# Six numerator places, a longer lag and seven weight places for the first batch, under a new written order of steps

## The chip, the cores and the metric

The kernel runs on one core of a Trainium2 chip. The metric is device time in microseconds, the median of several executions. "Before" and "after" are two versions of one program that compute the same outputs. TensorE is named PE in the profile, VectorE DVE, ScalarE ACT, GpSimd POOL and SyncE SP.

## What the kernel computes

The input is four sequences (batches) of 1024 tokens with 128 features, all in 32-bit floats. Each batch passes through two transformer layers of different kinds. After every block the residual is added and the sum is normalised.

```
L0 attention: x + global latent attention (16 heads of 8, causal, latent 32)
              then x + local attention (16 heads, window 32)
L0 FFN:       8 experts, the best 2 of each token; hidden 512, gelu
L1 attention: linear attention, phi(q) (sum k v^T) / (z q), width 64
L1 FFN:       2 layers, each: token shift, 8 heads of 64, window 64,
              rotary with xpos; then shift, norm, gated gelu MLP (341)
```

For the global attention one sequence needs, per head, `softmax(mask(q k^T / sqrt(8))) v` over 1024 by 1024 positions. For the experts each token goes through `gelu(x W1[e] + b1[e]) W2[e] + b2[e]` for its two experts, and the results are weighted and added.

## The kernel before

**Three streams.** For each batch the work is cut into labelled steps of three streams: F (front, the two L0 attentions, 155 steps a batch), M (middle, experts and linear attention, 67 steps) and B (back, the two last layers, 211 steps). The string `RUNS` is an order written out by hand: `F156 M2 F1 ...` means 156 steps of F, then two of M, and so on, 1732 in all. Every engine's program is a set of generators that `interleave` drives through this one order, so each engine issues its share of a step when the order comes to that step. Nothing is chosen at run time: an engine waits at a semaphore until its operands are there, and whatever is behind it on that engine waits too. F of a batch must end before its M, and M before its B. So the order begins with F of batch 0 alone, goes on with M of batch 0 beside F of batch 1, then B of batch 0 beside the rest of F and M of the next batch, and ends with 212 steps of B alone.

**Places in PSUM.** `plan` walks the same order and gives every step its PSUM slot, the one least recently used. Score products take slots of two banks (D). Until B begins there are three of these, so scores run at most three units ahead of the numerators.

**Global attention.** It is done in two halves of 512 queries. A unit is (g, kc, jp): a head group g of 4, a block kc of 128 keys and a head pair jp. A unit has two score products (line 893), one Exp on ScalarE that writes the numerators into a place of `P` (line 1380), and, for the blocks on the diagonal (all four blocks of half 0, the last four of half 1), a multiplication by the triangle `tri` on GpSimd (line 2249). Two units make a pair; `values` then adds the pair's eight value products (line 845). A diagonal pair's value products wait for its masks, the others for the Exps. `global_units` issues the value products of a pair behind the scores of the next pair, a lag of one. `P` has four places (`PRING`), two pairs: an Exp waits until the pair that had its place has had its value products (`pair_done`). On diagonal blocks a unit has 512, 384, 256 and 128 queries, so half 0 has 32 masks and half 1 has 32.

**Experts.** Tokens are sorted by expert into 23 slots of 128 rows (`SLOTS`), so 12 pairs (`PAIRS`). GpSimd scatters the rows to DRAM by 16 indirect DMAs (line 2274), SP loads them back, TensorE turns them. For pair i there are first products `h` (line 1069), Gelu on ScalarE (line 1493), second products `eo` (line 1080), and a copy on VectorE (line 1939). The weights of one slot are one DMA of 514 KB into a place of `W12`; there are four (`WRING`), two of them in the tensors `W12_0` and `W12_1` (`W` in the profile) and two in the middle arena. SP loads the first four slots at step `slots`, and the two slots of pair i + 2 once `eo` of pair i has been computed. Exp and Gelu are in different tables of ScalarE, and a change from one to the other loads a table.

**Memory of the last layers.** The back arena holds the buffers of stream B (`fkT`, `U`, `GL` and others) and, before B begins, raw tables at its start.

## Time and profile before

| | us |
|---|---|
| median of 3 runs | 2119.18 |
| lowest and highest run | 2110.17, 2125.24 |
| the profiled execution | 2124.15 |
| its span | 2122.3 |
| mean granted clock of TensorE | 0.866 |

The profiled execution is 4.97 us above the median. The clock is a share of 2.4 GHz; a stretch at 0.50 ran at 1.2 GHz throughout. Busy times are a union of an engine's instructions; an instruction that was issued and is held by its operand counts as idle before it.

### The profile page before, as it was taken

To read this page: it belongs to the slowest core of one execution; us is meant where nothing else is said; L and a number is where in the kernel's file an instruction comes from. 1 tells how busy PE (TensorE), PEld (TensorE's weight loads), DVE (VectorE), ACT (ScalarE), POOL (GpSimd) and SP (SyncE) were. 2 spreads that over 40 slices of the span, in tenths; PEclk is the share of its full clock that TensorE was granted. 3 is DMA by queue.
4 is the path that set the end of the run, shared out by engine and by line. 5 is a ranking of instruction groups with operands and counts; after the bars stand their busy time and mean duration, and the time that the engine had idled before them with its cause. 6 is when DMAs were issued, how large, how long until landed. Compare 5 with 4: busy or idle time off the path is not lost.

```text
span 2122.3 us, 37408 instructions
## 1 busy us (share of the span) xinstructions
PE 1676.8 (79%) x13911; PEld 1088.1 (51%) x13911; DVE 1106.5 (52%) x2039; ACT 1225.7 (58%) x2809; POOL 781.3 (37%) x654
## 2 busy tenths in 40 slices
PE   3865377697896899889787888889797795788786
PEld 2214355343565666553464766544574673556563
DVE  4114600055875644665768444664865343565573
ACT  3663156354663788648664786479554673256562
POOL 2430312234533345336415246255406233153450
PEclk7786677777897999989998998899998998789997
DMA  5000123201111333001002342010003341010110
GB/s 148 1 1 1 54 91 99 79 6 55 34 31 60 89 112 104 23 17 38 21 9 76 103 136 73 2 28 24 16 7 102 119 128 39 5 43 24 29 26 11
DMA packets 64215, 109.54 MB, mean 52 GB/s; under 512 B 12464, under 2 KB 37284, under 8 KB 63908
## 3 DMA queue, kind: packets, MB, share of 16 engines
q1 hardware_dynamic: 58339, 98.23, 15.9%
q0 software_dynamic: 4096, 8.40, 1.3%
q8 instruction: 113, 1.85, 0.4%
q10 hardware_dynamic: 1600, 0.52, 0.1%
q14 instruction: 67, 0.54, 0.1%
HBM read 74.40 MB, written 15.93 MB: 43 GB/s over the span
## 4 chain that ended last, share of the span: by engine, by line
PE 47%; DVE 18%; ACT 13%; issue 9%; POOL 5%; DMA 4%; another core or an unknown queue 2%; SPq 1%; ACTq 0%; DVEq 0%; POOLq 0%
PE PX L845 5%; PE PX L1069 4%; PE PX L1237 4%; PE PX L1257 3%; PE PX L1170 3%; PE PX L1080 3%; ACT back_arena L1545 3%; ACT front_arena L1380 3%; PE PX L893 2%; PE PX L1191 2%; POOL front_arena L2249 2%; DMA middle_arena<-in_W 2%; ACT middle_arena L1493 2%; PE PX L1293 2%
## 5 line engine op out<-in xcount | busy, mean ns | idle before, releaser
L1380 ACT ACTIVATE front_arena<-PX 128x1024 f32<-128x1024 f32 (+3 forms) x384 | 294.5, 821 | 121.2 <-PE PX L893 106.7
L2249 POOL TENSOR_TENSOR front_arena<-front_arena,tri 128x256 f32<-128x256 f32 x256 | 196.0, 781 | 406.8 <-ACT front_arena L1380 406.0
L2312 POOL TENSOR_TENSOR back_arena<-back_arena 128x512 f32<-128x512 f32 x128 | 190.0, 1489 | 375.8 <-DVE back_arena L2108 375.7
L1237 PE MATMUL PX<-wqkv,hT 128*128 128x512 f32 x384 | 218.8, 663 | 27.7 <-ACT back_arena L1545 16.4
L845 PE MATMUL PX<-front_arena 128*32 128x512 f32 (+3 forms) x1536 | 192.7, 576 | 52.8 <-POOL front_arena L2249 36.4
L1545 ACT ACTIVATE back_arena<-PX,fnm 128x128 f32<-128x128 f32 x512 | 181.3, 374 | 85.0 <-DVE fnm L2115 84.6
L2317 POOL TENSOR_TENSOR fy<-fm,minus_half 128x16 f32<-128x16 f32 x64 | 191.8, 2996 | 56.5 <-DVE fm L2131 54.7
L2115 DVE TENSOR_REDUCE fnm<-PX 128x4 f32<-128x512 f32 x128 | 88.3, 690 | 150.3 <-PE PX L1257 133.8
L1257 PE MATMUL PX<-back_arena 64*64 64x128 f32 x2048 | 143.4, 280 | 0.2 <-ACT back_arena L1583 0.2
L893 PE MATMUL PX<-front_arena 32*128 32x512 f16 (+3 forms) x768 | 122.9, 367 | 26.2 <-ACT middle_arena L1493 10.4
L1939 DVE COPY middle_arena<-PX 128x256 f32<-128x256 f32 (+1 forms) x48 | 19.8, 413 | 234.1 <-PE PX L1080 234.1
L1257 PEld LDWEIGHTS PX<-back_arena 64*64 64x64 f32 x2048 | 111.9, 136 | 53.7 <-issue 51.7
L1170 PE MATMUL PX<-xTb,w 128*128 128x512 f32 (+1 forms) x192 | 113.5, 725 | 20.0 <-ACT back_arena L1571 11.2
L2105 DVE TENSOR_TENSOR back_arena<-PX,xpos 128x512 f32<-128x512 f32 x128 | 88.0, 688 | 73.6 <-ACT back_arena L1554 69.1
L893 PEld LDWEIGHTS PX<-front_arena 32*128 32x128 f16 x768 | 29.5, 94 | 167.1 <-issue 110.3
L1545 ACT ACTIVATION_READ_ACCUMULATOR back_arena<-PX,fnm 128x1 f32 x512 | 109.1, 213 | 0.0
L1293 PE MATMUL PX<-ident,back_arena 128*128 128x128 f32 x512 | 78.3, 286 | 34.0 <-DVE back_arena L2142 27.2
L1284 PE MATMUL PX<-ident,back_arena 128*128 128x128 f32 x512 | 82.5, 298 | 27.0 <-DVE back_arena L2122 13.2
L1237 PEld LDWEIGHTS PX<-wqkv,hT 128*128 128x128 f32 x384 | 64.2, 203 | 74.3 <-issue 47.9
L2122 DVE TENSOR_TENSOR back_arena<-back_arena,fy 128x1024 f32<-128x1024 f32 x64 | 80.6, 1259 | 36.6 <-POOL fy L2317 35.0
L1293 PEld LDWEIGHTS PX<-ident,back_arena 128*128 128x128 f32 x512 | 59.4, 146 | 71.1 <-issue 55.8
L2142 DVE TENSOR_TENSOR back_arena<-back_arena,frd 128x512 f32<-128x512 f32 x128 | 94.6, 739 | 1.9 <-DVE front_arena L1829 0.2
(294 smaller groups left out, 3500.6 us busy)
## 6 DMA issues: line engine op xcount, KB each, us to landing
W<-in_W SPq DMA_DIRECT2D x48, 514.0 KB
middle_arena<-in_W SPq DMA_DIRECT2D x44, 514.0 KB
back_arena<-back_arena SPq DMA_DIRECT2D x128, 128.0 KB, 2.3
xpos<-x_tables SPq DMA_DIRECT2D x64, 128.0 KB, 2.2
y_rows<-middle_arena SPq DMA_DIRECT2D x20, 256.0 KB, 5.5
...
```

The costliest lines, as they stand in the source:

```text
L845: ins = pe.matmul(o[32 * ct:32 * ct + 32, 512 - n:512], Vaug[:, kc, 2 * (g // 2) + r, :], pb[:, r, 0:n], start=(kc == 0), stop=(kc == kcs ...
L893: ins = pe.matmul(p[:, r, 0:n], KT[rows, c:c + 128], QT[rows, 2 * (g % 2) + jp, q0:q0 + n], start=True, stop=True)
L1170: pe.matmul(p[0:m, :], w1[:, l, o + c0:o + c0 + m], xTb[:, :], start=True, stop=True).then_inc(filled(b, "f" + n, l, h, c), 1)
L1237: pe.matmul(p, hT[:, 128 * i:128 * i + 128], wqkv[:, l, c:c + 512], start=True, stop=True).then_inc(filled(b, "f" + n, l, i), 1)
L1257: ins = pe.matmul(p[ww, 128 * c:128 * c + 128].rearrange("p (a b) -> p a b", a=2), fqT[rr, c, ww], keys, start=False, stop=True, skip_grou ...
L1293: ins = pe.transpose(p[:, 128 * c:128 * c + 128], fP[:, 4 * r + c, :], ident[:, :])
L1380: act.activation(pb[:, :, 0:n], p[:, :, 0:n], ACT.Exp, scale=INV_SQRT_HD).then_inc(freed(b, "S", half, g, kc, jp), 1)
L1545: ins = act.activation(fP[:, h, :], p[:, c:c + 128], ACT.Exp, bias=fnm[:, h:h + 1], accum_out=fden[:, h:h + 1])
L2142: dve.tensor_tensor(fP[:, ws], fP[:, ws], frd[:, ws].unsqueeze(2).to_broadcast([128, 4, 128]), ALU.mult).then_inc(sg("softmax"), 1)
L2249: pool.tensor_tensor(pb, pb, tri[:, :].unsqueeze(1).to_broadcast([128, 2, 128]), ALU.mult).then_inc(sg("masked"), 1)
L2312: pool.tensor_tensor(T1[k % 2][:, hs, :], T1[k % 2][:, hs, :], T2[:, hs, :], ALU.add).then_inc(sg("rot"), 1)
L2317: pool.tensor_tensor(fy[:, :], fm[:, :], minus_half[:, :], ALU.pow).then_inc(sg("inverse"), 1)
```

## The change

It gives batch 0 alone other resources, and it replaces the order of steps.

- Batch 0 has six places for numerators instead of four: `P`, the first two thirds of `U`, and the two `GL` buffers taken as one. The Exp, the mask and the value products all take their place from `numerator_places(b)`.
- In batch 0, `global_units` issues the value products two pairs behind the scores; at the end of a half, `pv_last` issues the two that are left. Batches 1 to 3 keep a lag of one and four places.
- Batch 0 has seven places for expert weights instead of four; the three others lie in the back arena behind the raw tables and ahead of `fkT`. SP loads seven slots at step `slots`, and after `eo` of pair i the slots 2i + 7 and 2i + 8. Batches 1 to 3 keep four. `weights_in` counts the loads that each place has had.
- `RUNS` is another order of the same 1732 steps. The first 162 places and the last 212 are the same. In the expert stage of batch 0, 22 instead of 29 steps of F stand between `h` 0 and the last `eo`; the first step of B stands 10 places earlier. From the start of M of batch 1 on, a step stands about 1.2 places from where it was on average, at most 16.

The first and last lines of the two orders stand here, and the rest of the diff in full.

```diff
--- before.py
+++ after.py
@@ -299,38 +299,37 @@
 
 
 RUNS = """
-F156 M2 F1 M1 F1 M2 F1 M4 F2 M1 F2 M1 F2 M1 F4 M5 F1 M1 F2 M1 F1 M2 F2 M3
-F4 M4 F5 M2 F8 M3 F4 M2 F1 M2 F3 M5 F1 M2 F1 M1 F1 M1 F1 M1 F6 M3 F5 M2
-F2 M1 F3 M1 F5 M1 F5 M1 F2 M1 F2 M1 F1 M1 F3 M1 F2 M1 F1 M1 F3 M1 F4 M1
-F2 M2 F10 M1 F11 B2 F1 B2 F2 B2 F3 B4 F1 B4 F1 B1 F1 B1 F2 B3 F1 B1 F1 B7
-F1 B2 F1 B9 F1 B7 F1 B4 F1 B3 F1 B1 F2 B2 F1 B1 F1 B1 F2 B2 F2 B1 F1 B1
-F1 B2 F1 B1 F1 B2 F3 B4 F1 B4 F1 B2 F1 B4 F1 B2 F1 B1 M1 F1 B1 M2 B1 M1
...
-B1 M1 B2 M2 B1 M3 B5 M1 B1 M1 B1 M1 B2 M1 B1 M1 B2 M4 B2 M1 B1 M3 B2 M2
-B1 M1 B212
+F156 M2 F1 M1 F1 M1 F1 M3 F1 M1 F1 M2 F3 M1 F1 M4 F3 M1 F2 M1 F4 M1 F1 M3
+F1 M4 F2 M1 F3 M4 F12 M5 F2 M2 F2 M7 F5 M1 F2 M1 F4 M2 F2 M1 F2 M1 F1 M1
+F2 M2 F7 M1 F1 M1 F4 M1 F6 M1 F1 M1 F1 M1 F3 M1 F2 M1 F1 M1 F3 M1 F6 M2
+F3 M1 F1 M1 F7 B1 F11 B1 F2 B4 F3 B4 F1 B2 F1 B3 F1 B2 F3 B3 F1 B9 F1 B1
+F1 B9 F1 B6 F1 B4 F1 B4 F2 B1 F1 B1 F1 B1 F2 B1 F1 B2 F1 B1 F1 B2 F1 B1
+F1 B1 F2 B2 F3 B3 F1 B6 F1 B1 F1 B3 F1 B3 F1 B1 M1 F1 M1 B1 M1 B1 M1 B1
...
+M2 B5 M4 B1 M1 B7 M2 B1 M2 B3 M2 B2 M1 B1 M1 B1 M1 B1 M1 B1 M1 B1 M2 B1
+M1 B1 M2 B2 M1 B1 M3 B1 M1 B212
 """
 
 
@@ -549,9 +548,11 @@
         fPT = carve(ba, [128, 8, 128])
         fOT = carve(ba, [128, 4, 512])
         fqT = carve(ba, [128, 4, 128])
+        fkT_at = ba[1]
         fkT = carve(ba, [128, 4, 2, 2, 64])
         U = carve(ba, [128, 3, 512])
-        GL = [carve(ba, [128, 512]) for i in range(2)]
+        GL_both = carve(ba, [128, 1024])
+        GL = [GL_both[:, 512 * i:512 * i + 512] for i in range(2)]
 
         PX = ctx.enter_context(nc.psum_tensor("PX0", [128, 4096], F32))
 
@@ -631,6 +632,21 @@
                          ("w1", [128, DEPTH, 2 * HID]), ("qs", [128, DEPTH, 2, DH]), ("xp", [128, NT, 2, 2, DH]),
                          ("win", [128, 2, 128]), ("xq", [128, DEPTH, NT, 2, 2, DH])):
             raw[n] = carve(ba, shape)
+
+        more_w = [carve(ba, [128, ROW]) for _ in range(3)]
+        assert ba[1] * 4 <= fkT_at * 4
+        more_p = [U[:, 0:2, :].rearrange("p a b -> p (a b)"), GL_both]
+
+        def weight_places(b):
+            return W12 + (more_w if b == 0 else [])
+
+        def weights_in(b, j):
+
+            n = len(weight_places(b))
+            return j % n, sum(len(range(j % n, SLOTS, len(weight_places(q)))) for q in range(b) if j % n < len(weight_places(q))) + j // n + 1
+
+        def numerator_places(b):
+            return P + (more_p if b == 0 else [])
 
         first, second = [], []
 
@@ -711,10 +727,11 @@
                         for T in range(4):
                             sp.dma_start(Xv[b % XRING][32 * u:32 * u + 32, T], src[u, :, T]).then_inc(sg(f"x_in{b % XRING}"), 16)
 
-                def load_experts(i):
-                    for j in range(2 * i, min(2 * i + 2, SLOTS)):
+                def load_experts(b, js):
+                    for j in js:
                         e = sp.value_load(expert[0:1, j:j + 1], min_val=0, max_val=E - 1)
-                        sp.dma_start(W12[j % WRING], A["W12"][bass.ds(e, 1)].rearrange("o p n -> (o p) n")).then_inc(sg(f"w_in{j % WRING}"), 16)
+                        k = weights_in(b, j)[0]
+                        sp.dma_start(weight_places(b)[k], A["W12"][bass.ds(e, 1)].rearrange("o p n -> (o p) n")).then_inc(sg(f"w_in{k}"), 16)
 
                 x_slots, y_slots = (r.rearrange("(p t) d -> p t d", t=SLOTS) for r in (x_rows, y_rows))
 
@@ -738,17 +755,17 @@
                     for b in range(B):
                         yield middle_at(b, "slots")
                         sp.wait_ge(sg("experts"), b + 1)
-                        for i in range(WRING // 2):
-                            load_experts(i)
+                        ahead = len(weight_places(b))
+                        load_experts(b, range(ahead))
                         yield middle_at(b, "sT", 0)
                         sp.wait_ge(sg("x_rows"), 256 * (b + 1))
                         for i in range(2):
                             sp.dma_start(xs[:, 8 * i:8 * i + 8, :], x_slots[:, 8 * i:8 * i + 8, :]).then_inc(sg(f"xs_in{i}"), 16)
                         for i in range(PAIRS):
                             yield middle_at(b, "eo", i)
-                            if i + WRING // 2 < PAIRS:
+                            if 2 * i + ahead < SLOTS:
                                 read(sp, b, "eo", i)
-                                load_experts(i + WRING // 2)
+                                load_experts(b, range(2 * i + ahead, min(2 * i + ahead + 2, SLOTS)))
                             if i % 2:
                                 is_free(sp, b, "eo", i)
                                 j = 2 * i - 2
@@ -833,6 +850,7 @@
                     if kc == 0:
                         fill(pe, b, "O", half, g)
                     o = slot(b, "O", half, g)
+                    places = numerator_places(b)
                     if kc >= 4 * half:
                         pe.wait_ge(sg("masked"), masked_before(b, half, g, kc, 1) + 1)
                     else:
@@ -840,7 +858,7 @@
                         is_free(pe, b, "S", half, g, kc, 1)
                     for r in range(2):
                         for jp in range(2):
-                            pb = P[(2 * pair + jp) % PRING].rearrange("p (j n) -> p j n", j=2)
+                            pb = places[(2 * pair + jp) % len(places)].rearrange("p (j n) -> p j n", j=2)
                             ct = 2 * r + jp
                             ins = pe.matmul(o[32 * ct:32 * ct + 32, 512 - n:512], Vaug[:, kc, 2 * (g // 2) + r, :],
                                             pb[:, r, 0:n], start=(kc == 0), stop=(kc == kcs - 1), skip_group_check=True)
@@ -875,7 +893,7 @@
 
                 def global_units(b, half):
 
-                    lag = None
+                    lag, behind = [], 2 if b == 0 else 1
                     for n_, (g, kc, jp) in enumerate(attention_units(half)):
                         pair = (16 * half) + n_ // 2
                         yield front_at(b, "S", half, g, kc, jp)
@@ -894,11 +912,12 @@
                                             start=True, stop=True)
                         ins.then_inc(filled(b, "S", half, g, kc, jp), 1)
                         if jp == 1:
-                            if lag is not None:
-                                values(b, half, *lag)
-                            lag = (g, kc, pair)
+                            if len(lag) == behind:
+                                values(b, half, *lag.pop(0))
+                            lag.append((g, kc, pair))
                     yield front_at(b, "pv_last", half)
-                    values(b, half, *lag)
+                    for late in lag:
+                        values(b, half, *late)
 
                 def merged(*parts):
 
@@ -1063,10 +1082,10 @@
                         p = fill(pe, b, "h", i).rearrange("p (a c n) -> p a c n", a=2, c=HC)
                         is_free(pe, b, "sT", i // 4)
                         for j in range(2 * i, min(2 * i + 2, SLOTS)):
-                            loads = (SLOTS - j % WRING + WRING - 1) // WRING
-                            pe.wait_ge(sg(f"w_in{j % WRING}"), 16 * (loads * b + j // WRING + 1))
+                            k, loads = weights_in(b, j)
+                            pe.wait_ge(sg(f"w_in{k}"), 16 * loads)
                             for c in range(HC):
-                                ins = pe.matmul(p[:, j % 2, c, :], W12[j % WRING][:, 128 * c:128 * c + 128],
+                                ins = pe.matmul(p[:, j % 2, c, :], weight_places(b)[k][:, 128 * c:128 * c + 128],
                                                 xsT[j // 8 % 2][:, 128 * (j % 8):128 * (j % 8) + 128], start=True, stop=True)
                         ins.then_inc(filled(b, "h", i), 1)
 
@@ -1078,7 +1097,7 @@
                         for j in range(2 * i, min(2 * i + 2, SLOTS)):
                             for c in range(HC):
                                 ins = pe.matmul(p[:, 128 * (j % 2):128 * (j % 2) + 128], hbuf[i % 2][:, j % 2, c, :],
-                                                W12[j % WRING][:, HF + 128 * c:HF + 128 * c + 128], start=(c == 0), stop=(c == HC - 1))
+                                                weight_places(b)[weights_in(b, j)[0]][:, HF + 128 * c:HF + 128 * c + 128], start=(c == 0), stop=(c == HC - 1))
                         ins.then_inc(filled(b, "eo", i), 1)
 
                 def experts(b):
@@ -1373,10 +1392,11 @@
                         k = 32 * half + n_
                         n = min(512, 512 - 128 * (kc - 4 * half))
                         p = read(act, b, "S", half, g, kc, jp).rearrange("p (j n) -> p j n", j=2)
-                        if k >= PRING:
-
-                            act.wait_ge(*pair_done(b, (k - PRING) // 2))
-                        pb = P[k % PRING].rearrange("p (j n) -> p j n", j=2)
+                        places = numerator_places(b)
+                        if k >= len(places):
+
+                            act.wait_ge(*pair_done(b, (k - len(places)) // 2))
+                        pb = places[k % len(places)].rearrange("p (j n) -> p j n", j=2)
                         act.activation(pb[:, :, 0:n], p[:, :, 0:n], ACT.Exp, scale=INV_SQRT_HD).then_inc(freed(b, "S", half, g, kc, jp), 1)
 
                 def local_numerators(b, half):
@@ -1491,7 +1511,7 @@
                         for j in range(2 * i, min(2 * i + 2, SLOTS)):
                             for c in range(HC):
                                 ins = act.activation(hbuf[i % 2][:, j % 2, c, :], p[:, j % 2, c, :], ACT.Gelu_apprx_tanh,
-                                                     bias=W12[j % WRING][:, HF + HC * 128 + c:HF + HC * 128 + c + 1])
+                                                     bias=weight_places(b)[weights_in(b, j)[0]][:, HF + HC * 128 + c:HF + HC * 128 + c + 1])
                         ins.then_inc(freed(b, "h", i), 1)
 
                 def to_hT(b, name, l, h):
@@ -2245,7 +2265,8 @@
                                 if kc >= 4 * half:
                                     yield front_at(b, "S", half, g, kc, jp)
                                     is_free(pool, b, "S", half, g, kc, jp)
-                                    pb = P[n_ % PRING].rearrange("p (j n) -> p j n", j=2)[:, :, 0:128]
+                                    places = numerator_places(b)
+                                    pb = places[(32 * half + n_) % len(places)].rearrange("p (j n) -> p j n", j=2)[:, :, 0:128]
                                     pool.tensor_tensor(pb, pb, tri[:, :].unsqueeze(1).to_broadcast([128, 2, 128]),
                                                        ALU.mult).then_inc(sg("masked"), 1)
                         yield front_at(b, "nrm", 1)
```

## Rows read from the trace of the kernel before

**Rows 1.** The page's parts 1 and 2: span, TensorE, granted clock.

```profile
span 2122.3 us, 37408 instructions
PE 1676.8 (79%) x13911; PEld 1088.1 (51%) x13911; DVE 1106.5 (52%) x2039; ACT 1225.7 (58%) x2809; POOL 781.3 (37%) x654
PEclk7786677777897999989998998899998998789997
```

**Rows 2.** Windows by stage: stretch, length, busy time of each engine, clock, DMA.

```profile
43.00:79.70 36.70, 28.97 (x198) 5.79 (x198) 2.98 (x9) 20.38 (x33) 22.71 (x32) 0.59 0.00 1
79.70:147.30 67.60, 54.06 (x411) 13.31 (x408) 5.84 (x21) 50.85 (x65) 22.54 (x32) 0.87 0.00 1
147.30:278.00 130.70, 65.08 (x597) 52.15 (x596) 69.92 (x158) 33.55 (x41) 27.04 (x25) 0.65 0.10 33
278.00:403.00 125.00, 87.10 (x555) 67.26 (x555) 7.45 (x20) 70.23 (x144) 21.79 (x31) 0.75 0.30 95
403.00:510.00 107.00, 89.80 (x595) 36.34 (x594) 47.96 (x100) 58.30 (x75) 45.99 (x52) 0.76 0.12 36
510.00:1760.00 1250.00, 1064.47 (x9411) 719.72 (x9409) 748.72 (x1355) 816.13 (x1961) 512.17 (x395) 0.92 0.20 58
```

**Rows 3.** Waits, 43 to 147 us: who waited for whom, total, times, longest.

```profile
ACT front_arena L1380 <- PE PX L893: 30.9, 25, 2.8
PEld PX L845 <- POOL front_arena L2249: 21.6, 24, 1.6
PE PX L845 <- POOL front_arena L2249: 16.3, 22, 1.4
```

**Rows 4.** Timeline, one pass over a head group: start, length, instruction, idle before it.

```profile
104.25 7.05 ACT L1380 ACTIVATE front_arena<-PX 128x1024 f32<-128x1024 f32 x8
...
112.07 1.80 ACT L1380 ACTIVATE front_arena<-PX 128x512 f32<-128x512 f32 x4 [0.77 <-PE PX L893]
...
114.20 0.64 PE L845 MATMUL PX<-front_arena 128*32 128x256 f32 x8 [0.98 <-POOL front_arena L2249]
...
115.20 7.44 ACT L1380 ACTIVATE front_arena<-PX 128x1024 f32<-128x1024 f32 x8 [1.33 <-PE PX L893]
```

**Rows 5.** Windows of 5 us, in which the granted clock rises.

```profile
80.00:85.00 5.00, 3.91 (x20) 0.67 (x22) 0.14 (x1) 4.17 (x5) 0.00 (x0) 0.52 0.00 0
85.00:90.00 5.00, 5.00 (x24) 1.90 (x20) 1.23 (x6) 2.21 (x4) 0.00 (x0) 0.50 0.00 0
90.00:95.00 5.00, 4.51 (x36) 1.73 (x28) 1.23 (x6) 3.63 (x6) 1.42 (x2) 0.96 0.01 2
```

**Rows 6.** Timeline, an expert pair: loads issued, then its first products and activations.

```profile
310.88 1.43 SPq L717 DMA_DIRECT2D W<-in_W  x2
314.49 3.62 PEld L1069 LDWEIGHTS PX<-middle_arena,W 128*128 128x128 f32 x16 [4.53 <-issue]
314.52 3.89 PE L1069 MATMUL PX<-middle_arena,W 128*128 128x128 f32 x16 [4.37 <-DMA W<-in_W]
...
318.51 2.17 ACT L1493 ACTIVATE middle_arena<-PX,W 128x128 f32<-128x128 f32 x8 [7.16 <-PE PX L1069]
...
342.44 2.21 PE L1069 MATMUL PX<-middle_arena,W 128*128 128x128 f32 x16
```

**Rows 7.** Waits in the expert stage of batch 0, 278 to 403 us.

```profile
PE PX L1069 <- DMA W<-in_W: 13.7, 4, 4.4
PE PX L845 <- POOL front_arena L2249: 7.8, 5, 2.4
PE PX L1069 <- DMA middle_arena<-in_W: 7.3, 4, 5.0
```

**Rows 8.** Groups by line in the same stretch: count, busy us, mean ns.

```profile
L1493 ACT ACT_TABLE_LOAD x9 | 11.5, 1283 | 24.8 <-PE PX L1069 24.8
L1380 ACT ACT_TABLE_LOAD x9 | 11.5, 1283 | 0.2
```

**Rows 9.** GpSimd's timeline: row scatters of batch 0 beside and after four weight loads.

```profile
251.07 1.62 POOL L2274 DMA_INDIRECT x_rows<-X,rows  x1 [0.30 <-issue]
253.00 0.95 POOL L2274 DMA_INDIRECT x_rows<-X,rows  x1 [0.30 <-issue]
```

More of the change, by code:

```diff
@@ L301 @@
 RUNS = """
-F156 M2 F1 M1 F1 M2 F1 M4 F2 M1 F2 M1 F2 M1 F4 M5 F1 M1 F2 M1 F1 M2 F2 M3
-F4 M4 F5 M2 F8 M3 F4 M2 F1 M2 F3 M5 F1 M2 F1 M1 F1 M1 F1 M1 F6 M3 F5 M2
-F2 M1 F3 M1 F5 M1 F5 M1 F2 M1 F2 M1 F1 M1 F3 M1 F2 M1 F1 M1 F3 M1 F4 M1
-F2 M2 F10 M1 F11 B2 F1 B2 F2 B2 F3 B4 F1 B4 F1 B1 F1 B1 F2 B3 F1 B1 F1 B7
-F1 B2 F1 B9 F1 B7 F1 B4 F1 B3 F1 B1 F2 B2 F1 B1 F1 B1 F2 B2 F2 B1 F1 B1
-F1 B2 F1 B1 F1 B2 F3 B4 F1 B4 F1 B2 F1 B4 F1 B2 F1 B1 M1 F1 B1 M2 B1 M1
-B1 M2 B2 M1 F1 M1 B3 M1 B1 M1 B4 M4 F1 M1 B1 F1 B1 F2 B1 F1 B2 M1 F1 M1
@@ L309 @@
-B1 F2 M1 B1 F1 M1 B1 M1 B1 F1 B1 M1 B1 F1 M1 B2 F1 B1 F1 B2 M1 B1 M1 B5
-F1 B1 F1 B2 M2 B4 F1 B2 M2 B2 F1 B2 F2 B3 F1 M2 B1 F1 B3 F1 B1 F2 B2 M2
-B1 M1 B2 F1 B2 F1 B1 F1 B1 M2 B2 F2 B2 F1 B2 F1 M2 B1 F2 B2 F2 B1 F1 M2
-B1 F1 B1 F1 B1 F1 B2 F1 M2 B2 F2 B1 M2 B1 M1 B1 F1 B1 F1 M1 B1 F1 B1 M1
-B4 M3 B1 F1 B3 F1 M2 B1 M1 B3 F1 B1 F1 M1 B3 F1 B3 M1 B2 F2 M1 F2 B2 M1
-B3 F1 M1 F1 M2 B1 M1 B2 F1 M1 B1 M2 F1 B1 F2 B2 M2 B2 M1 B3 M1 F3 B1 F3
-B3 F1 B1 F1 B2 F2 B2 F3 B1 F1 B1 F2 B2 F1 B2 F1 B1 F3 B1 F1 B1 F2 B2 F1
@@ L316 @@
-B1 F2 B2 F1 B1 F1 B1 F1 B1 F2 B1 F1 B1 F1 B5 F1 B2 F1 B1 F1 B1 F3 B1 F5
-B2 F1 B1 F2 B2 F2 B2 F4 B1 F3 B2 F1 B1 F1 B2 F1 B4 F1 B2 F2 B1 F2 B2 F1
-B1 F4 B2 F1 B1 F1 B2 F1 B1 F2 B2 F4 B2 F2 B1 F2 B1 F2 B3 F2 B1 F1 B3 F1
-B3 F1 B1 F2 B4 M1 F1 B1 F1 M1 B1 M1 F1 M1 B2 M1 B1 F1 B2 M2 F1 B1 F1 B1
-M1 B1 F2 M2 B2 F2 M1 B1 M1 B3 M1 F1 B1 M1 B1 M1 B4 M1 B8 M1 F1 M1 B1 M1
-F1 B2 M3 B3 F1 M2 B1 F1 B1 F1 M2 B3 F2 B2 M2 B2 F1 B1 F2 B2 M2 B4 F1 B1
-F1 B4 M3 B4 F1 B1 F2 B2 M2 B5 F1 B2 M2 B1 F2 B2 F1 M2 B7 F1 B1 M2 B3 M2
@@ L323 @@
-B1 F1 M1 B2 F2 B2 M1 B1 M1 F1 M1 B7 M2 B1 M1 B1 M2 F1 B4 M1 B5 M1 F2 M1
-F2 B1 M1 F2 B1 F1 B1 M3 B1 F1 M2 B1 M1 B1 M1 F2 B1 M1 F1 B3 M1 B4 M1 F1
-B1 F1 M1 F1 B2 F3 B2 F4 B3 F2 B1 F2 B1 F2 B1 F1 B1 F1 B2 F1 B1 F1 B1 F2
-B1 F4 B2 F3 B1 F1 B1 F2 B2 F3 B2 F2 B1 F1 B1 F1 B1 F1 B2 F2 B1 F1 B1 F1
-B1 F1 B1 F1 B1 F2 B1 F3 B1 F1 B1 F2 B1 F1 B2 F1 B1 F2 B1 F3 B2 F1 B2 F2
-B1 F1 B1 F1 B2 F1 B1 F1 B2 F1 B1 F1 B2 F3 B3 F3 B4 F1 B1 F3 B1 F8 B3 F2
-B1 F1 B1 F2 B2 F2 B2 F6 B2 F3 B2 F1 B6 F1 B3 F1 B1 F1 B1 F1 B4 M1 B1 M3
@@ new lines @@
+F1 B9 F1 B6 F1 B4 F1 B4 F2 B1 F1 B1 F1 B1 F2 B1 F1 B2 F1 B1 F1 B2 F1 B1
+F1 B1 F2 B2 F3 B3 F1 B6 F1 B1 F1 B3 F1 B3 F1 B1 M1 F1 M1 B1 M1 B1 M1 B1
+M3 B2 F1 M1 B1 M4 B2 M1 B1 M1 B1 F1 B1 M1 F1 B2 M1 B2 F3 B3 M1 B1 F2 B1
+M1 F1 B1 F2 B1 M2 B1 M1 B1 F1 B1 F1 B1 M1 B1 F1 B2 M1 B1 M1 B5 F1 B1 F1
+B2 M1 B1 M1 B3 F1 B2 M2 B2 F1 B2 F1 B1 M2 B2 F1 B2 F1 B1 F1 B1 F1 B1 F1
+B1 M1 F1 B2 M1 B1 M1 B1 F1 B2 F1 B1 F1 B1 M2 B1 F2 B2 F1 B1 F1 B2 M2 B1
+F2 B2 F2 B1 F1 M2 B1 F2 B2 F2 B2 M2 B2 F2 B1 M2 B1 M1 B1 F2 B1 F1 B3 F1
@@ new lines @@
+M1 B1 M1 B1 M2 B1 M2 F1 B5 F1 B1 M1 B3 M2 F1 B4 F1 B3 M1 B1 F2 B1 M1 F1
+M1 B3 F1 B1 F1 M1 F1 M2 B1 M1 B1 F1 M1 B1 M1 B1 M1 F1 B2 M1 F1 B2 M1 B2
+M1 B2 F1 M1 F3 B1 F4 B2 F1 B1 F1 B2 F1 B2 F2 B1 F3 B1 F1 B4 F2 B1 F1 B1
+F1 B1 F2 B2 F2 B2 F3 B1 F2 B1 F4 B2 F1 B2 F2 B4 F1 B1 F1 B3 F2 B1 F2 B1
+F1 B1 F2 B2 F1 B1 F2 B1 F1 B1 F1 B1 F3 B1 F4 B2 F1 B2 F1 B3 F1 B3 F1 B2
+F3 B4 F5 B1 F1 B1 F1 B1 F1 B2 F1 B1 F2 B1 F2 B1 F2 B2 F6 B4 F1 B2 F2 B2
+F1 B4 F1 B1 F2 B3 F1 M1 B1 F1 M1 F1 M2 B4 F1 M1 B3 M1 F1 B1 M2 F2 M1 B2
@@ new lines @@
+F2 M2 B1 F1 M1 B5 F1 M3 B5 F1 B1 M1 F1 B4 M1 B3 M1 B2 M1 B1 M1 B1 M1 B1
+F2 B2 M3 B4 M2 B1 F1 B1 F2 B1 M2 B3 F2 B1 F1 B1 M2 B3 F1 B2 F1 B3 M1 B1
+M1 B2 M1 B2 F2 B1 F1 B2 M2 B6 F1 B1 M2 B1 F2 B2 F1 M2 B6 F1 B2 M2 B3 M2
+B1 F2 B2 M1 F1 M1 B3 M1 B4 M2 B1 M1 B2 M2 B2 M1 B1 F2 B3 F1 B1 M1 B4 M1
+F2 M1 B1 F1 M1 B1 F3 B1 M3 B1 F4 B1 M2 B1 M1 F1 B2 M1 B2 M2 B1 M1 B3 F4
+M1 B2 F2 B1 F2 B5 F3 B1 F3 B1 F1 B1 F1 B3 F2 B2 F3 B3 F2 B2 F1 B1 F6 B1
+F1 B1 F1 B1 F1 B1 F2 B1 F1 B1 F1 B1 F1 B1 F5 B2 F3 B1 F1 B1 F3 B1 F1 B1
@@ L334 @@
+F2 B1 F1 B1 F1 B2 F2 B1 F1 B1 F1 B3 F1 B1 F1 B1 F2 B2 F2 B5 F1 B1 F2 B1
+F1 B2 F3 B2 F1 B1 F2 B2 F1 B2 F11 B3 F1 B1 F2 B3 F2 B1 F2 B2 F6 B2 F1 B1
+F2 B1 F1 B6 F1 B3 F2 B2 F1 B5 M4 B1 M1 B2 M4 B2 M1 B3 M1 B4 M1 B5 M3 B1
+M1 B11 M1 B4 M1 B1 M2 B1 M1 B6 M3 B6 M4 B8 M2 B8 M3 B5 M2 B7 M2 B5 M2 B7
+M2 B5 M4 B1 M1 B7 M2 B1 M2 B3 M2 B2 M1 B1 M1 B1 M1 B1 M1 B1 M1 B1 M2 B1
+M1 B1 M2 B2 M1 B1 M3 B1 M1 B212
 """
```

2 lines of the change are left out of this document (removed).

## Prediction

> **What bounds the kernel now.** I read the page first. TensorE is busy for 1676.8 of 2122.3 us, more than any other engine, and the clock granted to it is lowest in the first quarter of the span [rows 1]. Busy shares are averages over stages, so the second view is the table of windows by stage [rows 2]: half 0 of the first batch's global attention (43.0 to 79.7), half 1 (to 147.3), the local layer and routing (to 278), the experts of batch 0 (to 403), the rest of that middle (to 510), then all that runs with three streams (to 1760). The reader should see two things. In half 0 no engine is busy throughout: TensorE 28.97 of 36.70, GpSimd 22.71, ScalarE 20.38. In half 1 TensorE has 54.06 and ScalarE 50.85 of 67.60. So these stages are bound by waits between engines. Later, TensorE is busy for 1064.47 of 1250 us.
>
> Who waits for whom is the third view. From 43 to 147 us TensorE's value products waited 16.3 us for masks of GpSimd, their weight loads 21.6 us (overlapping the former), and ScalarE waited 30.9 us for scores [rows 3]. The timeline shows why: value products for pair k stand on TensorE ahead of the scores of pair k + 2, so a value product that waits 0.98 us for its mask holds up the scores, and ScalarE then idles 0.77 and 1.33 us in a pass over a head group [rows 4]. In the experts of batch 0, first products waited 13.7 and 7.3 us for weights [rows 7]. One such wait is seen whole: loads issued at 310.88 us, when the former second products had freed their places, and first products starting at 314.52 after 4.37 us of idle [rows 6].
>
> **The first batch's global attention.** No work is removed: each mask, Exp and product is still issued. What changes is that a value product comes one pair later, when its mask is done, and that an Exp has six places, so that the longer lag does not stop it.
>
> Half 0: the bounds come from [rows 2]. With the waits gone and the clock as it was, the stretch can't be shorter than TensorE's 28.97 us, a gain of 7.7; half of that is the low end, 4. If the clock doubles, TensorE is no longer the longest and the 32 masks on GpSimd are, 22.71 us plus some 3 at both ends: a gain of 11. I take 7, near the first, as the masks can be late by no more than two pairs.
>
> Half 1: ScalarE's own 50.85 us, with 2 us at the ends, would leave a gain of 15. Around the masked blocks of the pass that ends at 115.20, ScalarE idles 0.77 + 1.33 = 2.1 us [rows 4]; four such passes make 8.4. The first pass also holds the output projection of half 0 and ran mostly at half clock up to 90 us [rows 5]; I add 3 for it. That is 11, with 7 and 15 as ends: 7 if the first pass gains nothing.
>
> Here the clock matters, and the row comes first. From 85 to 90 us TensorE was busy for all of 5.00 us at a clock of 0.50, which is 1.2 GHz; in the next 5 us the clock was 0.96 [rows 5]. The Trainium skill, in "TensorE: Matmul & The Clock Gate", Part 1, says that the throttled clock is the default and that activity releases it. These rows agree with it; by that rule alone half 0 would gain its 11 rather than 7.
>
> At the end of each half two pairs instead of one are left for `pv_last`. Their masks are the ones that were waited for before; 0.64 us for a value group is the added length [rows 4], and it lies inside the ends that I left.
>
> **The experts of batch 0 and the rest of that middle.** With seven places the slots of pair i + 3 are loaded behind `eo` of pairs i and i - 1, one and a half pairs earlier than now. A load that TensorE waited 4.37 us for [rows 6] then has a pair's first products (2.21 to 3.89 us) and more in front of it. The gain is at most the waits, 13.7 + 7.3 = 21.0 us [rows 7]. The new order also changes between Exp and Gelu 11 times instead of 17 in this stage; now there are 18 table loads of 1283 ns [rows 8], so 6 times 1.28 = 7.7 us go from ScalarE. High end: 21.0 + 7.7 = 28.7. The low end comes from what is late next: the Gelu. Its eight activations take 2.17 us and a table 1.28, together 3.45, and where no front unit stands between, only the next first products, 2.21 us at the higher clock, cover it [rows 6, 8]. That exposes up to 1.24 us per pair, 13.6 over 11 pairs, and 21.0 - 13.6 leaves 7. I take 17: nearer the high end, since front units still stand in most of these places. The masks that front units of batch 1 waited for, 7.8 us [rows 7], stay, as its lag is one.
>
> Ten units of the front that used to run before the back's first step now run behind it. That moves work and removes none; the two orders have the same front and middle steps, and all but two of the back, behind them when the second token transposes of batch 1 come. I cost it at nothing: the work that is moved is TensorE work that runs there as here.
>
> SP issues three more loads ahead of the row loads, at 1.43 us for two [rows 6]: 2.1 us on a queue that then waits for the scatter anyway. The scatters themselves, 16 on GpSimd, are a chain ahead of the experts. One took 1.62 us beside the four loads and 0.95 after them [rows 9]. Three more loads lie beside about four more scatters: at most 4 times 0.67 = 2.7 us, at least nothing; I take 1, since most of the scatters beside the present loads were shorter than 1.62. The Trainium skill, in "Trainium Kernel Development and Optimization", Key Constraints, says that transfers of all queues run on the same 16 engines and interleave; by that the higher end would hold, and the sum would be 1.7 us lower.
>
> **The rest.** B of batch 0 starts earlier by the sum of these, and all later stages have no clock of their own: each waits for the one before. The new order there differs by 1.2 places on average. TensorE idles 1250 - 1064.47 = 185.5 us in that stretch [rows 2]; a fifteenth more or less of it is 12 us either way. I take 0, as nothing in the rows speaks for either sign.
>
> **The sum.** 7 + 11 + 17 - 1 = 34 us. Against the profiled execution, 2124.15, that is 2090; that one stood 4.97 us above the median, so the forecast is **2085 us**. The low ends give 4 + 7 + 7 - 2.7 - 12 = 3, the high ends 11 + 15 + 28.7 + 12 = 67.
>
> **The rivals.**
>
> *The clock rises early and stays.* If the clock rises in half 0 as it did after 90 us [rows 5], halves 0 and 1 gain 11 and 15; in the experts the clock was 0.75 [rows 2], and fewer waits there would let it rise too, so the weights give some 25. Together 50: 2069 us. Against it: at a doubled clock TensorE has less to do and waits for ScalarE. Chance 0.13. The skill's rule on the clock named above would lead here.
>
> *Other waits take the places.* The weights arrive but the Gelu is late (gain 7), and in the attention the clock does not move (4 + 7): 18 - 1 gives 17, so 2102 us. For it: ScalarE was busy for 70.23 of 125 us in the experts [rows 2]. Chance 0.18.
>
> *It doesn't do what it says.* Masks on GpSimd pace the attention as much as the lag did, and the extra places stay unused: a gain of 3 to 10, 2112 us. Against it: GpSimd had 22.71 and 22.54 us in stretches of 36.70 and 67.60. Chance 0.08.
>
> *The new order is worse under three streams.* One place of the order is about 2122/1732 = 1.2 us. A step that an engine reaches too early holds up all behind it, since no engine can pass a waiting instruction. If TensorE's idle of 185.5 us between 510 and 1760 grows by 30%, 56 us, it eats the 34 and leaves the kernel 22 us slower: 2141 us. From there it decides. Against it: a step stands only 1.2 places from its old one on average. Chance 0.06.
>
> The forecast itself: 0.55. About 1% (21 us) is what a measurement of this kernel can tell from no change. Faster by more, below 2098: 0.52 of the forecast's 0.55, 0.13, and 0.05 of the second rival, 0.70. Within 1%: 0.03, 0.13 and 0.08, 0.24. Slower: 0.06. The range of 2060 to 2114 leaves out the far end of the first rival, the slow case and part of the third, less than 0.2 together.
>
> **What will show it.** In the profile after: value products of batch 0 no longer idle for line 2249; half 0 in about 30 us and half 1 in about 57; ScalarE's activations in half 1 nearly without gaps; no idle before line 1069 that ends with a weight DMA in batch 0; 12 table loads in the experts instead of 18; the back's first step earlier by 34 us plus the ten units' time; and the same 1250 us, within 12, from there to the end of the last middle. I would be wrong if TensorE idle time in the first 510 us only changes its releaser, if scores then wait for free slots in PSUM (they run at most three units ahead), or if the stretch after 510 us grows by what was won.

## The result and the profile after

The changed kernel takes 2055.97 us (median of 10 executions, 2041.87 to 2068.86) where the kernel before, measured beside it, takes 2120.29. The ratio is 0.9708, with a 95% interval of 0.9675 to 0.9741. It is 64 us faster. The forecast was 34 us faster, 2085; the measured time lies 4 us below the forecast range. The profiled execution after took 2058.6 us.

The page after, its parts 1 and 2, against [rows 1]:

```profile
span 2056.8 us, 37396 instructions
PE 1653.1 (80%) x13911; PEld 1070.1 (52%) x13911; DVE 1102.0 (54%) x2039; ACT 1219.2 (59%) x2805; POOL 786.0 (38%) x654
PEclk7996588769988997999889998899999997789997
```

TensorE executes the same number of instructions and is busy 23.7 us less. The page cuts the span in 40 equal slices; the clock is higher in slices 2 and 3, where the attention lies, 9 and 9 tenths instead of 7 and 8; further on it is higher in some slices and lower in others. The windows by stage, with each stage's new bounds, against [rows 2] (start and end, length, busy time of PE, PEld, DVE, ACT and POOL, granted clock, DMA share, GB/s):

```profile
43.00:69.60 26.60, 22.06 (x198) 5.34 (x198) 3.02 (x9) 19.73 (x33) 22.27 (x32) 0.87 0.01 2
69.60:126.80 57.20, 51.00 (x406) 13.54 (x406) 5.85 (x21) 50.06 (x65) 22.54 (x32) 0.94 0.01 1
126.80:259.30 132.50, 67.15 (x618) 51.89 (x619) 69.94 (x158) 37.21 (x45) 29.95 (x29) 0.67 0.13 44
259.30:332.40 73.10, 64.68 (x525) 50.27 (x525) 7.66 (x21) 57.60 (x130) 16.43 (x23) 0.90 0.45 140
332.40:438.30 105.90, 87.48 (x538) 35.92 (x536) 45.18 (x96) 51.80 (x66) 43.62 (x47) 0.71 0.07 21
```

The two halves of the attention went from 36.7 and 67.6 us to 26.6 and 57.2. The expert stage went from 125 to 73.1 us, 51.9 us less, three times the 17 of the forecast. Part of that is only moved, since fewer front units stand in it. So the fair measure is a stretch that has nearly the same work in both kernels: from the last row scatter of batch 0 to the first of batch 1. Before, and then after:

```profile
268.90:658.10 389.20, 305.82 (x2431) 193.67 (x2433) 174.25 (x351) 214.20 (x453) 128.00 (x118) 0.80 0.18 53
```

```profile
247.70:596.60 348.90, 289.39 (x2427) 173.40 (x2425) 172.22 (x351) 207.19 (x447) 129.20 (x117) 0.83 0.18 55
```

It is 40.3 us shorter. TensorE's idle time (length less busy) fell from 83.4 to 59.5, that is by 23.9, and its busy time by 16.4 for nearly the same instructions (2427 instead of 2431, as the bounds are GpSimd's and a few fall on the other side). The last scatter of batch 0 comes 21.2 us earlier, the first of batch 1 61.5 us earlier; from there to the end the two traces take 1464.2 and 1460.2 us.

Waits after, in the attention of batch 0 (43 to 126.8 us), against [rows 3]:

```profile
ACT front_arena L1400 <- PE PX L911: 9.9, 9, 2.9
PE PX L863 <- POOL front_arena L2270: 1.3, 2, 0.7
```

ScalarE waits 9.9 us for scores instead of 30.9, and value products 1.3 us for masks instead of 16.3; at the two places in the back arena it is 1.9 and 1.2 us more.

Waits after, in the expert stage, against [rows 7], and its table loads, against [rows 8]:

```profile
PE PX L863 <- POOL front_arena L2270: 3.6, 4, 1.5
PE PX L1099 <- ACT middle_arena L1513: 3.4, 3, 1.5
```

```profile
L1513 ACT ACT_TABLE_LOAD x6 | 7.7, 1283 | 6.4 <-PE PX L1088 6.4
L1400 ACT ACT_TABLE_LOAD x6 | 7.7, 1283 | 0.1
```

No wait for a weight DMA is left. Second products (line 1099) wait 3.4 us for the Gelu, and there are 12 table loads instead of 18.

### The profile page after: what moved, and what is told of

It is laid out like the page before. It is cut to its first block, busy times and chain, and to the rows that moved or that the text cites. A ratio compares the mean times of both kernels' runs of the same rounds, so it can differ in the third digit from the quotient of the medians.

```text
span 2056.8 us, 37396 instructions
## 1 busy us (share of the span) xinstructions
PE 1653.1 (80%) x13911; PEld 1070.1 (52%) x13911; DVE 1102.0 (54%) x2039; ACT 1219.2 (59%) x2805; POOL 786.0 (38%) x654
## 3 DMA queue, kind: packets, MB, share of 16 engines
q1 hardware_dynamic: 58339, 98.23, 16.3%
## 4 chain that ended last, share of the span: by engine, by line
PE 48%; DVE 19%; ACT 14%; issue 9%; POOL 5%; DMA 3%; another core or an unknown queue 2%; SPq 1%; ACTq 0%; DVEq 0%; POOLq 0%
PE PX L863 5%; PE PX L1256 4%; PE PX L1276 4%; PE PX L1189 4%; PE PX L1088 4%; ACT back_arena L1565 3%; PE PX L1210 3%; PE PX L1099 2%; PE PX L911 2%; ACT middle_arena L1513 2%; ACT front_arena L1400 2%; PE PX L1200 2%; POOL front_arena L2270 2%; PE PX L1312 2%
## 5 line engine op out<-in xcount | busy, mean ns | idle before, releaser
L1400 ACT ACTIVATE front_arena<-PX 128x1024 f32<-128x1024 f32 (+3 forms) x352 | 271.2, 823 | 115.5 <-PE PX L911 85.4
L2270 POOL TENSOR_TENSOR front_arena<-front_arena,tri 128x256 f32<-128x256 f32 x234 | 184.2, 802 | 357.1 <-ACT front_arena L1400 356.4
L863 PE MATMUL PX<-front_arena 128*32 128x512 f32 (+3 forms) x1408 | 174.3, 568 | 27.3 <-POOL front_arena L2270 20.0
L911 PE MATMUL PX<-front_arena 32*128 32x512 f16 (+3 forms) x768 | 123.6, 359 | 38.5 <-ACT front_arena L1400 14.5
L1303 PE MATMUL PX<-ident,back_arena 128*128 128x128 f32 x512 | 77.9, 286 | 26.6 <-DVE back_arena L2142 13.7
L2323 POOL TENSOR_TENSOR bs_y<-bs_m,minus_half 128x4 f32<-128x4 f32 x24 | 25.1, 1044 | 190.8 <-DVE bs_m L2057 190.8
```

Source lines behind the costliest of these rows:

```text
L863: ins = pe.matmul(o[32 * ct:32 * ct + 32, 512 - n:512], Vaug[:, kc, 2 * (g // 2) + r, :], pb[:, r, 0:n], start=(kc == 0), stop=(kc == kcs ...
L911: ins = pe.matmul(p[:, r, 0:n], KT[rows, c:c + 128], QT[rows, 2 * (g % 2) + jp, q0:q0 + n], start=True, stop=True)
L1400: act.activation(pb[:, :, 0:n], p[:, :, 0:n], ACT.Exp, scale=INV_SQRT_HD).then_inc(freed(b, "S", half, g, kc, jp), 1)
L2270: pool.tensor_tensor(pb, pb, tri[:, :].unsqueeze(1).to_broadcast([128, 2, 128]), ALU.mult).then_inc(sg("masked"), 1)
```

## Experiments

The gains in us below are differences of two medians; the ratios beside them give up to 5 us less or more. A window is that of one traced execution.

Three parts can be switched apart: the attention of batch 0 (six places, lag of two), its seven weight places, and the order. The rows below that span some 350 to 400 us are always the stretch from the last scatter of batch 0 to the first of batch 1.

**The weight places alone.** The kernel after with the old order, `more_p` left out and `behind` set to 1.

```diff
+            return W12 + (more_w if b == 0 else [])
...
+                            k, loads = weights_in(b, j)
+                            pe.wait_ge(sg(f"w_in{k}"), 16 * loads)
```

> Old order, attention as before; only the seven weight places of batch 0. Theory 1 (the weight waits and the clock that falls in them carry the gain of the expert stage): the 21 us of waits go, the granted clock of the stage rises from 0.75 to 0.85 or more, and the total falls by 25 to 40 us. Rival (the order carries it: fewer changes between Exp and Gelu and fewer front units between): the waits go, but the stage shortens by at most 21 us and the total falls by 8 to 18 us, as other waits take the places.

Measured: 2086.83 us, ratio 0.987 (0.9828 to 0.9913), 31 us faster. The stretch, and then the stage from the first expert product to the last first product, with the same stage of the kernel before behind it:

```profile
271.50:630.00 358.50, 295.37 (x2423) 180.83 (x2425) 173.72 (x351) 214.40 (x453) 128.33 (x118) 0.82 0.18 54
281.00:372.70 91.70, 72.33 (x529) 53.41 (x529) 7.03 (x19) 67.26 (x137) 21.30 (x30) 0.83 0.35 109
```

```profile
278.20:399.20 121.00, 83.29 (x529) 63.64 (x529) 7.02 (x19) 67.22 (x137) 21.24 (x30) 0.75 0.31 98
```

The order is the same and so are the 529 TensorE instructions of the stage. Idle time fell from 37.7 to 19.4 us, and the busy time of those 529 from 83.29 to 72.33, as the granted clock went from 0.75 to 0.83. So 18.3 us are idle time, and 11.0 us are busy time of the same instructions at the higher clock. No wait for a weight is left in this stage. This is theory 1, with a clock a little lower than it said.

**The order alone.** The kernel before with the new `RUNS`.

> The new order with the resources of before: four numerator places, lag of one, four weight places. Theory 1 (the order alone gives little): total within 10 us of before, with more than 21 us of waits for weights, since fewer front units stand between the pairs. Rival (the order carries much of the gain): the total falls by 15 us or more.

Measured: 2127.07 us, ratio 1.0046 (1.0016 to 1.0076), 10 us slower.

```profile
265.60:674.10 408.50, 311.69 (x2405) 196.14 (x2406) 172.78 (x351) 207.56 (x447) 127.86 (x117) 0.78 0.17 51
```

```profile
PE PX L1068 <- DMA middle_arena<-in_W: 24.3, 9, 5.0
PE PX L1068 <- DMA W<-in_W: 14.5, 7, 4.5
```

First products waited 24.3 + 14.5 = 38.8 us for weights instead of 21.0. This is theory 1, and it fits its reason, that fewer front units stand between the pairs beside each load. With four places this order costs 19 us in the stretch (408.5 against 389.2); the traced execution took 2139.43 us, 12 above its median, so part of the 19 may be its own.

**The weight places under the new order**, with the attention as before, run in two series.

> New order and seven weight places, attention of batch 0 as before. Both theories: the total falls by 40 to 46 us, all but the 20 us of the attention. A sum of less than 35 would mean that the faster attention also helps the stages behind it.

> New order and seven weight places, attention of batch 0 as before, once more. Theory 1 (the attention's 20 us arrive whole at the end): 15 us or more above the changed kernel. Rival (part of it is given back, as the expert stage behind it starts at another phase of the clock and B ends no earlier): 5 to 12 us above it.

Measured: 2064.99 us, ratio 0.9763 (0.9718 to 0.9808), and in the second series 2072.17, ratio 0.9789 (0.9749 to 0.9829). That is 52 us faster where 40 to 46 was expected, and in the second series 44. The second stands 13 us above the kernel after of its own series (2058.78), between the two theories (15 or more, 5 to 12). The stretch in the first series:

```profile
267.80:610.90 343.10, 281.57 (x2404) 173.05 (x2404) 173.75 (x351) 207.20 (x447) 128.26 (x117) 0.86 0.19 56
```

The same order that cost 19 us with four places gives 15.4 with seven (343.1 against 358.5; in the second series the stretch takes 343.5). The view says how: idle time is 61.5 us against 63.1 with the old order, nearly the same, but TensorE is busy for 281.57 instead of 295.37 us (the 19 instructions fewer lie at the bounds). The expert stage under the new order:

```profile
277.90:343.80 65.90, 56.38 (x493) 45.81 (x494) 6.28 (x17) 54.27 (x124) 16.48 (x23) 0.97 0.48 152
```

And in this stage the first products alone (busy time of TensorE and of its weight loads, then clock, DMA share, GB/s): before, with seven places, and with seven places under the new order:

```profile
278.20:399.20 121.00, 36.94 (x184) 33.49 (x184) 0.75 0.31 98
281.00:372.70 91.70, 29.83 (x184) 27.71 (x184) 0.83 0.35 109
277.90:343.80 65.90, 22.68 (x184) 21.33 (x184) 0.97 0.48 152
```

The order moves idle time out of the expert stage (from 19.4 to 9.5 us) to behind it (from 40.0 to 49.1), and the expert products then run at the higher clock; the idle time as a whole hardly changes. What left the stage are mostly waits of its front units. Under the old order with seven places these were

```profile
PE PX L864 <- POOL front_arena L2271: 9.0, 5, 2.5
PE PX L912 <- ACT middle_arena L1514: 6.0, 4, 2.2
```

that is, value products for masks, and scores behind the Gelu. Under the new order they are 4.3 and 1.1 us. Which part of the order does it, the seven front units that left the stage, the six saved table loads or the places of the other steps, no run separates.

**The attention alone**, old order and four weight places.

> Old order, four weight places; only the attention of batch 0 has six numerator places and the lag of two. Theory 1 (each part does its own work, and the stage after it is only shifted): halves 0 and 1 end about 20.5 us earlier as in the changed kernel, the expert stage keeps its 125 us, and the total falls by 18 to 22 us. Rival (the changed kernel's gain in the attention needs the new order): less than 10 us.

Measured: 2103.14 us, ratio 0.994 (0.9907 to 0.9973), 14 us faster, somewhat less than the 18 to 22 expected. The two halves:

```profile
43.00:72.10 29.10, 24.59 (x198) 5.55 (x198) 2.93 (x9) 19.87 (x33) 22.58 (x32) 0.76 0.01 2
72.10:131.30 59.20, 52.80 (x402) 14.49 (x398) 5.83 (x21) 49.83 (x65) 22.52 (x32) 0.91 0.00 1
```

The last scatter of batch 0 comes at 252.3 us instead of 268.9, 16.6 earlier, and the stretch behind it takes 389.9 us where it took 389.2; the gain doesn't need the new order.

**All resources under the old order.** The kernel after with the old `RUNS`.

> All the resources of the change (six numerator places, lag of two, seven weight places for batch 0) under the old order. If the parts add up: 31 for the weights alone and 14 for the attention alone, 45 us faster than before, about 2073, so that the order gives 17 to 20 us on top of the resources. If the order is what joins them: 35 us or less. The expert stage should last about 91 us, as with the weights alone under the old order.

Measured: 2071.87 us, ratio 0.9802 (0.9774 to 0.983). It is 46 us faster, so weights and attention add up (31 + 14), and the order adds the 13 to 16 us that are left to the kernel after (2058.78 and 2055.97 in its two series). The stretch, in an execution 6 us above its median:

```profile
253.10:615.70 362.60, 293.11 (x2435) 183.83 (x2435) 174.13 (x351) 214.15 (x453) 127.95 (x118) 0.84 0.18 53
```

**The lag without the places.** The kernel after with

```diff
-            return P + (more_p if b == 0 else [])
+            return P
```

> The changed kernel with four numerator places instead of six; the lag of two stays. Theory (the two belong together, since an Exp then waits for value products that TensorE issues only behind the scores of the Exp's own pair): ScalarE idles some 0.7 us in each of 48 pairs, the attention of batch 0 takes 105 us or more instead of 84, and the total is 20 to 35 us above the changed kernel's. Rival (the lag alone is enough): within 5 us of the changed kernel.

Measured: 2105.83 us, ratio 0.9946 (0.9922 to 0.997), 50 us above the kernel after, where 20 to 35 was expected. Its two halves, and ScalarE's wait in the second:

```profile
43.00:85.30 42.30, 33.08 (x196) 6.70 (x195) 3.08 (x9) 20.71 (x33) 22.76 (x32) 0.50 0.01 1
85.30:183.60 98.30, 79.61 (x411) 17.06 (x408) 5.61 (x20) 52.16 (x65) 22.79 (x32) 0.57 0.00 1
```

```profile
ACT front_arena L1400 <- PE PX L863: 44.2, 29, 2.8
```

The mechanism is the one expected, but the size is not: an Exp waits for value products (line 863) 44.2 us in half 1 alone, and the clock falls to 0.57, so TensorE's own work takes 79.61 us there instead of 51.00. The attention takes 140.6 us, 36 more than before the change.

**The places without the lag.** The kernel after with `behind` at 1.

> The changed kernel with a lag of one instead of two; six numerator places stay. Theory: value products wait for their masks as before, TensorE idles some 18 us in the attention of batch 0, which takes 100 to 104 us, and the total is 12 to 20 us above the changed kernel's. Rival (more places are what counts): within 5 us of the changed kernel.

Measured: 2060.5 us, ratio 0.9752 (0.9715 to 0.9789). The attention of batch 0 and its waits:

```profile
43.00:76.70 33.70, 24.41 (x198) 5.30 (x195) 2.87 (x8) 20.38 (x33) 22.65 (x32) 0.75 0.01 1
76.70:145.80 69.10, 56.48 (x410) 12.74 (x406) 5.82 (x21) 51.37 (x65) 22.58 (x32) 0.82 0.00 1
```

```profile
PE PX L863 <- POOL front_arena L2270: 12.1, 15, 1.5
```

In the attention the theory holds: 102.8 us and 12.1 us of waits for masks, so the places alone give 1.5 us of 104.3. In the total it misses: 4.5 us above the kernel after by the medians and 8 to 9 by the ratios, not 12 to 20; whether the rival's figure, within 5, is met can't be told. That is taken up under **Open** below.

**Weight waits filled with useless products.** The kernel before with this ahead of a pair's wait for weights:

```diff
+                        if b == 0 and i in (4, 8, 9, 10, 11):
+                            for k in range(8 if i != 9 else 4):
+                                pe.matmul(p[:, 0, k % HC, :], ident[:, :], xsT[i // 4 % 2][:, 0:128], start=True, stop=True)
```

> The kernel before with added products of no use, 36 in all, on TensorE ahead of the five longest weight waits of batch 0 (pairs 4 and 8 to 11); their results are overwritten. Every wait stays, only TensorE does something in it. Theory (the idle time also costs clock): the granted clock of the expert stage rises from 0.75 to 0.85 or more, the busy time at 1.2 GHz falls by 15 us or more, and the stage gets 6 to 14 us shorter although work is added. Rival (the idle time is all that the waits cost): the stage is as long as before or up to 8 us longer, as the added products run over the end of the waits.

Measured: 2109.72 us, ratio 0.9972 (0.994 to 1.0004). The expert stage:

```profile
280.30:398.90 118.60, 86.42 (x601) 67.20 (x601) 7.02 (x19) 67.31 (x137) 21.27 (x30) 0.83 0.32 100
```

The clock went from 0.75 to 0.83, so 601 instructions (the 36 products are 72 of them) take 86.42 us where 529 took 83.29. The stage got 2.4 us shorter, between the two theories, and the total can't be told from that of the kernel before (the interval holds 1). My reading, which no run tests, is that a load still starts behind second products and takes its time, so that a faster clock mostly makes the rest of its wait longer. The run shows that filled waits raise the clock; how much of the gain that alone would be worth it doesn't show.

**Useless products in the waits for the query split.** The kernel after, with 28, 24 and 36 products ahead of `pe.wait_ge(sg("split"), ...)` in both front layers of batch 0 and the first of batch 1; beside it the kernel after once more.

```diff
-                                p = fill(pe, b, "qT", a, i).bitcast(F16).rearrange("p (j n) -> p j n", j=2)
+                                warm = fill(pe, b, "qT", a, i)
+                                for k in range({(0, 0): 28, (0, 1): 24, (1, 0): 36}.get((b, a), 0) if i == 0 else 0):
+                                    pe.matmul(warm[:, 128 * (k % 8):128 * (k % 8) + 128], ident[:, :], ident[:, :], start=True, stop=True)
+                                p = warm.bitcast(F16).rearrange("p (j n) -> p j n", j=2)
```

> The changed kernel with 88 products of no use on TensorE (28, 24 and 36) in the three longest waits for the query split, in the front of batch 0 (13 to 15 us each) and of batch 1 (20 us); their results are overwritten. No wait is removed. Theory (idle time lowers the clock and the work behind it pays): the busy time at 1.2 GHz between the attention of batch 0 and the first expert product falls by 8 us or more below the 45 of the changed kernel, and the stage gets 2 to 6 us shorter; the total is 2 to 8 us lower. Rival (the clock behind a wait does not matter to the total, as these stages hang on VectorE and GpSimd): the same total within 2 us.

> The changed kernel once more, as the measure for the other three of this series. All theories: 2050 to 2062.

Measured: 2057.67 us with them (ratio 0.9722, 0.9696 to 0.9748) and 2058.78 without (0.9714, 0.9687 to 0.9741). From the end of the attention to the last scatter, with and without:

```profile
130.10:249.50 119.40, 72.02 (x700) 61.70 (x701) 67.92 (x155) 31.75 (x39) 26.15 (x25) 0.73 0.12 40
```

```profile
132.00:252.80 120.80, 59.40 (x579) 48.19 (x572) 67.92 (x155) 31.65 (x39) 26.13 (x25) 0.68 0.11 39
```

The rival's figure holds: the totals are 1.1 us apart. TensorE was busy 12.6 us more, the clock is 0.73 instead of 0.68, and the stretch is 1.4 us shorter. The rival's reason holds in part. In the kernel after, the chain of work that ends last in this stretch, followed back in two parts, lies on VectorE for some 58 us of 121, on TensorE for some 41 and on GpSimd for some 3; so a faster TensorE can shorten only a third of it, and why that third gave 1.4 us alone is not shown.

**Seven weight places for the last batch too.** The kernel after with

```diff
+        fa[1] = 0
+        last_w = [carve(fa, [128, ROW]) for _ in range(3)]
...
-            return W12 + (more_w if b == 0 else [])
+            return W12 + (more_w if b == 0 else last_w if b == B - 1 else [])
```

> The changed kernel with seven weight places for the last batch too, the three others in the front arena, which is free by then. Its 9 to 11 us of waits for weights go. Theory (idle and clock together): 8 to 18 us lower than the changed kernel. Rival (the back's steps between the pairs already pay for them, or other waits take the places): within 5 us of it.

Measured: 2050.54 us, ratio 0.9678 (0.965 to 0.9706), the fastest of all, 8 us below the kernel after in the same series, the low end of the 8 to 18 that the theory gave; the two intervals overlap a little. The experts of batch 3, first to last first product, and before it the same stage of the kernel after in that series:

```profile
1582.60:1697.40 114.80, 97.48 (x909) 80.70 (x910) 45.18 (x80) 84.21 (x247) 31.54 (x16) 0.96 0.40 121
```

```profile
1584.40:1687.70 103.30, 92.60 (x910) 77.08 (x911) 45.21 (x80) 84.15 (x247) 31.60 (x16) 1.00 0.40 119
```

The stage is 11.5 us shorter, 4.9 of it in busy time at the higher clock.

## Why the prediction was off

**The step that failed** is the term for the experts of batch 0 and the rest of that middle: 17 us, with 28.7 as its high end. In the stretch that holds it, with nearly the same work in both kernels, the gain was 40.3 us in the first trace of the kernel after and 45.8 in the second, where the stretch is

```profile
252.80:596.20 343.40, 280.76 (x2404) 170.18 (x2405) 173.22 (x351) 207.05 (x447) 127.71 (x117) 0.85 0.19 56
```

Two things were missing from it. First, the clock. I priced the waits as idle time and left TensorE's own work at the length that it had, though the stage ran at 0.75 [rows 2]. The weights alone took 18.3 us of idle time, close to the 17, and 11.0 us of busy time that no line of the sum held. The first rival named this, but with only 8 us more for the stage, and a chance of 0.13. What was to pull the term down hardly came: second products wait 3.4 us for the Gelu, not up to 13.6, and the masks in this stage, 7.8 us that were to stay, cost 3.6.

Second, the order. I asked what its six saved table loads are worth and costed the ten moved units at nothing, "TensorE work that runs there as here". It did not run as there: the expert stage holds seven units fewer, and under the new order the expert products run at the higher clock. With seven weight places this order is worth 15.4 us without the new attention, 13.8 of it busy time. With the new attention it is worth 13.7 or 19.2 (362.6 to 348.9 in the first trace, to 343.4 in the second), of which 3.7 and 12.4 are busy time, so how its gain divides into idle and busy time stays loose. With four places it costs 19. I had weighed the two edits one by one: alone the places gain 30.7 us in the stretch and the order loses 19.3, together they gain 46.1 (389.2 to 343.1).

The high ends of the sum, 67 us, reach to 2052 and so hold the measured time, though the range stopped at 2060; but that would be luck: the term for the experts passed its own high end of 28.7.

The Trainium skill, in "TensorE: Matmul & The Clock Gate", Part 1, has the throttled clock as the default and activity as what releases it; the rows of the weights alone agree, 0.75 to 0.83 with 18.3 us less idle time and the same instructions.

**The attention** came out as forecast in its own stage: 7 + 11 = 18 us against 10.1 and 10.4 in the first trace and 7.5 and 7.8 in the second; the last scatter was 21.2 and 16.1 us earlier. (The low end of half 1 is a small slip: without the first pass its figures give 6.3, not 7.) The lag and the places are one edit, as the two runs that part them show. That ScalarE would bound half 1 holds in part: its gaps fell from 16.8 to 7.1 us, but TensorE is busy there as long, 51.00 us of 57.20 beside ScalarE's 50.06. The clock in half 0 was 0.87 in the first trace of the kernel after and 0.59 in the second, so the first rival's condition was met in one of them.

**The scatter** was costed at 1 us, with 2.7 as the end. The scatters beside the loads took as long as before: the fourth and the fifth, against [rows 9],

```profile
229.88 1.62 POOL L2295 DMA_INDIRECT x_rows<-X,rows  x1 [0.30 <-issue]
231.81 0.96 POOL L2295 DMA_INDIRECT x_rows<-X,rows  x1 [0.30 <-issue]
```

and the chain of 16 starts 22.4 us from first to last in both kernels. From the last scatter to the first expert product it is 9.5 us with the weights alone and 9.3 before. So three more loads cost it nothing. I had misread [rows 9]: before, the scatter of 0.95 us at 253.00 also ran beside the loads, with the DMA engines busy for 0.99 of the stretch,

```profile
252.00:254.00 2.00, 0.00 (x0) 0.00 (x0) 1.93 (x3) 0.00 (x0) 1.65 (x2) 0.50 0.99 356
```

and the ninth and the eleventh took 1.81 and 1.96 us when most of the loads' traffic was past (a share of 0.03 to 0.19). The Trainium skill, in "Trainium Kernel Development and Optimization", Key Constraints, has all queues on the same 16 engines; that may be, but here the scatters stand 0.30 us apart on GpSimd at the same lengths in both kernels, and the higher end did not hold.

**The later stages** were costed at 0 within 12 us. From the first scatter of batch 1 to the end they took 1464.2 us before, and 1460.2 and 1466.4 in the two traces after, so the order's changes there cost nothing that can be seen, and the slow rival fell. The back's first step came 69.4 us earlier (438.3 instead of 507.7), and from there to the last first product of batch 3 it is 1254.6 us where it was 1248.5, inside the 12 that were forecast.

**Open.** The attention moves the last scatter of batch 0 by 16 to 21 us, but the total by 14 alone, and by some 11 beside the rest (2067 against 2056 us, medians over both series). The lag-of-one run lost even less. In those traces the last stretch, behind the last first product of batch 3, takes 363.9 and 365.2 us with the new attention and 354.8, 361.2 and 356.5 without, for the same instructions in the same order; between these traces TensorE's busy time differs by up to 17 us. Over the traces of all the runs that stretch takes 354.4 to 365.2 us with the new attention and 354.8 to 366.1 without, so it doesn't follow the attention alone; single executions differ by as much as is missing. Where the rest of the attention's gain goes stays open. Nor did a run isolate the clock's share: it is read from busy times of equal instructions, and over the whole span TensorE's busy time fell by 23.7 us in the first trace after and by 6.4 in the second.
